# Two reorderings in a graph network kernel: the weights' low part against the scans on VectorE, and the square root against the projection's copies on ScalarE

### What does this kernel compute?

```python
edge_index = jnp.stack([src, dst])
x = x + _L0_gnn_ref(_layernorm(x, axis=-1), src, dst, ...)        # edges: attention, softmax by destination
x = x + _L0_ffn_ref(_layernorm(x, axis=-1)[None], ...)[0]         # experts
x = x + _L1_gnn_ref(_layernorm(x, axis=-1), edge_index, ...)      # messages, then sums over nodes
x = x + _L1_ffn_ref(_layernorm(x, axis=-1)[None], ...)[0]         # feed-forward for chosen rows

def _L0_gnn_ref(x, edge_src, edge_dst, W, a_src, a_dst):
    h = jnp.einsum('nf,hfo->nho', x, W)
    scores = jax.nn.leaky_relu(e_s[edge_src] + e_d[edge_dst], 0.2)
    m = jax.ops.segment_max(scores, edge_dst, num_segments=N)
    ex = jnp.exp(scores - m[edge_dst])
    denom = jax.ops.segment_sum(ex, edge_dst, num_segments=N)
    msg = (ex / jnp.maximum(denom[edge_dst], 1e-09))[:, :, None] * h[edge_src]
    return jax.nn.relu(jax.ops.segment_sum(msg, edge_dst, num_segments=N)).reshape(N, H * F_OUT)

def _L1_gnn_ref(h, ...):                       # h: rows after the layer norm
    up0, up1 = h0 @ W_up0, jnp.einsum('ncx,cd->ndx', h1, W_up1)
    m0e, m1e = ...                             # products of up[snd], the radial weights and edge_sh
    msg0, msg1 = jax.ops.segment_sum(m0e, rcv, num_segments=n), jax.ops.segment_sum(m1e, rcv, num_segments=n)
    A0, A1 = msg0 @ W_lin0, jnp.einsum('ncx,cd->ndx', msg1, W_lin1)
    vv = jnp.sum(A1 * A1, -1)
    B0, B1 = ...                               # polynomials in A0 and vv
    o0 = B0 @ WB0 + sc0; o1 = jnp.einsum('ncx,cd->ndx', B1, WB1) + sc1
    ...
```

### What was edited?

In the edge stage VectorE's list of a step had cuts, scans, normalise, low part; now it has cuts, low part, scans, normalise. In the message stage ScalarE's list ended a step with the copies of the projection (`ups`) and then the square root; now the square root comes ahead of the copies.

```diff
@@ -545,12 +545,12 @@  (VectorE, edge stage)
                     if n < EG:
                         cuts(n)
+                    if 0 <= n - 3 < GE_PIECES:
+                        low_part(n - 3)
                     if 0 <= n - 1 < EG:
                         scans(n - 1)
                     if 0 <= n - 2 < EG:
                         normalise(n - 2)
-                    if 0 <= n - 3 < GE_PIECES:
-                        low_part(n - 3)
@@ -2026,11 +2026,11 @@  (ScalarE, message stage)
                     if 0 <= n - 1 <= EG:
                         squares(n - 1)
                         weights(n - 1)
-                    if 0 <= n + 1 < EG:
-                        ups(n + 1)
                     if 0 <= n + 3 < EG:
                         act.wait_ge(stats_ready, n + 4)
                         act.activation(sd[:, (n + 3) % 4, :], mv[:, (n + 3) % 4, :, 1], ACT.Sqrt, bias=s.eps[:, 0:1]).then_inc(sd_ready, 1)
+                    if 0 <= n + 1 < EG:
+                        ups(n + 1)
                     if n - 2 == EG:
                         results(EG)
```

### Where does the old version spend its time?

The page is one execution under the profiler, slowest core; times in us unless marked ns, Lnnn a source line. Parts: engine busy times, 40 slices in busy tenths (PEclk is TensorE's granted clock), DMA queues, the critical chain, the costliest instruction groups (busy, mean ns, idle before and its releaser), DMA issues. The chain is left out here.

```text
span 3089.9 us, 54784 instructions
## 1 busy us (share of the span) xinstructions
PE 2660.3 (86%) x18588; PEld 2371.8 (77%) x18588; DVE 2157.9 (70%) x6209; ACT 1869.4 (61%) x4193; POOL 1631.4 (53%) x1578
## 2 busy tenths in 40 slices
PE   6687399569999999999996799949989646999997
PEld 5566133169999999999996577737779646999997
DVE  5688377557777777777775687749968675555664
ACT  4566267346666676767674677739968534444443
POOL 7577367767777777777773455321101005456552
PEclk8888589689999999999998899979999868999999
DMA  7987589441313332432431323227746501111110
GB/s 255 308 258 233 181 239 330 138 152 55 113 58 94 115 109 82 156 98 78 134 124 45 117 102 110 82 76 237 241 167 241 189 1 33 33 47 45 47 39 30
DMA packets 160039, 401.34 MB, mean 130 GB/s; under 512 B 65286, under 2 KB 69526, under 8 KB 156880
## 3 DMA queue, kind: packets, MB, share of 16 engines
q0 software_dynamic: 94240, 193.73, 19.6%
q1 hardware_dynamic: 64896, 182.92, 18.0%
q10 hardware_dynamic: 624, 21.19, 1.9%
HBM read 596.38 MB, written 161.70 MB: 245 GB/s over the span
## 5 line engine op out<-in xcount | busy, mean ns | idle before, releaser
L1387 PE MATMUL bank<-moe_x_high,moe_w 128*128 128x256 f32 x2752 | 501.2, 284 | 3.4 <-DVE moe_x_low L1347 1.9
L1387 PEld LDWEIGHTS bank<-moe_x_high,moe_w 128*128 128x128 f32 x2752 | 431.0, 193 | 3.9 <-DVE moe_x_low L1347 2.3
L1399 PE MATMUL bank<-moe_w,moe_h_high 128*128 128x256 f32 x1376 | 396.3, 288 | 1.5 <-DMA moe_w<-out,weights 1.5
L1387 PE MATMUL bank<-moe_x_low,moe_w 128*128 128x256 f32 x1376 | 390.3, 284 | 0.0
L1401 PE MATMUL bank<-moe_w,moe_h_low 128*128 128x256 f32 x1376 | 389.4, 283 | 0.0
L1400 PE MATMUL bank<-moe_w,moe_h_high 128*128 128x256 f32 x1376 | 389.2, 283 | 0.0
L1273 ACT ACTIVATE moe_h_raw<-bank,moe_biases 128x256 f32<-128x256 f32 x688 | 358.8, 521 | 28.5 <-PE bank L1387 28.5
L1274 ACT ACTIVATE moe_h_high<-bank,moe_biases 128x256 fp32r<-128x256 f32 x688 | 362.6, 527 | 0.0
L1359 DVE TENSOR_TENSOR moe_h_low<-moe_h_raw,moe_h_high 128x256 fp32r<-128x256 f32 x688 | 278.5, 426 | 16.6 <-ACT moe_h_high L1274 4.8
L1399 PEld LDWEIGHTS bank<-moe_w,moe_h_high 128*128 128x128 f32 x1376 | 264.0, 192 | 1.8 <-DMA moe_w<-out,weights 1.8
L1387 PEld LDWEIGHTS bank<-moe_x_low,moe_w 128*128 128x128 f32 x1376 | 265.1, 193 | 0.0
(11 more groups left out here) (413 smaller groups left out, 7998.8 us busy)
## 6 DMA issues: line engine op xcount, KB each, us to landing
rt_rows<-scratch_X SPq DMA_DIRECT2D x40, 512.0 KB, 8.4
scratch_D<-moe_zeros SPq DMA_DIRECT2D x40, 512.0 KB
ns_rows<-scratch_X SPq DMA_DIRECT2D x40, 512.0 KB, 3.4
ns_dd<-scratch_D POOLq DMA_DIRECT2D x40, 512.0 KB, 5.0
nu_rows<-scratch_X SPq DMA_DIRECT2D x40, 512.0 KB, 3.3
out<-nu_base POOLq DMA_DIRECT2D x40, 512.0 KB, 3.3
ge_whole<-in_moe_w SPq DMA_DIRECT2D x20, 512.0 KB, 3.7
rt_comp<-in_sh_row SPq DMA_DIRECT2D x80, 128.0 KB
```

Source lines behind the costliest of these rows:

```text
L1387: last = pe.matmul(bank, w1_of(k, which, c, f), xs[:, c, :], start=(c == 0 and xs is x[0] and which == 0), stop=(c == 1 and xs is x[1]))
L1399: pe.matmul(out, h[0][:, f, rows_j], w2_of(k, 0, f), start=(f == 0), stop=False)
```

### How long did it take before?

| what | value |
| --- | --- |
| time, median of 3 runs | 3096.5 us (3096.26 to 3097.51) |
| the profiled execution's own time, its span | 3091.79 us, 3089.9 us |
| busy over the whole span | TensorE 2660.3 us (86%), VectorE 2157.9 us, ScalarE 1869.4 us, GpSimd 1631.4 us |
| steady edge stage, 130 to 300 us | TensorE 137.98, VectorE 144.83, ScalarE 117.34, GpSimd 119.02 of 170 us; DMA share 0.79 |
| steady message stage, 1720 to 2000 us | TensorE 259.17, VectorE 220.10, ScalarE 212.05, GpSimd 126.76 of 280 us; granted clock 0.99 |
| waits of the edge stage, 30 to 330 us | VectorE for the load of the segment ids 33.1 us in 3 waits; ScalarE for the load of a weight piece 30.4 us in 4; GpSimd's gather for agg 18.1 us in 4 |

### What was predicted before the run?

The prediction took TensorE, which otherwise runs through, to bound the message stage, and GpSimd's issues without a stop to set the edge stage's end. Its sum was 3096.5 - 8.5 + 1.2, about 3089 us, range 3082 to 3096.

### What happened to the run time?

The edit hardly moved the run time (-0.18%).

The changed kernel takes 3088.4 us (median; 3087.03 to 3094.11) against 3095.34 us before (3090.35 to 3099.51), both in 12 runs: a ratio of 0.9982 with a 95% interval of 0.9974 to 0.9989, 0.18% faster. The forecast was 3089 us. The profiled executions are closer to each other (3090.24 and 3091.79 us) than the medians are, and what one profile shows of a stage has to be weighed with that.

What follows compares the result with a forecast made beforehand.

Steps and rivals of the forecast that it cites:

- The message stage: Message stage: with the square root ahead of the projection's copies, a net gain of 7 to 10 us.
- TensorE's wait for `bb`: Message stage, before the output product: 0.56 us a steady step; at most 0.73 us a step to win, 12.4 us.
- the copies' delay: Message stage: projection copies start after the square root, costing 0.15 to 0.31 us a step, 2.6 to 5.3 us.
- The edge stage: Edge stage: the low part ahead of scans and agg makes agg and the stage's end 1.2 us later, no gain.
- the opening one: Both stages: two engines are reordered, no instruction is added or removed, so only waits can move; no size given.
- The sum: Whole kernel: 3096.5 less 8.5 us from messages plus 1.2 us from edges, about 3089 us.
- The way to slower that the prediction named: Edge stage: shifted loads make VectorE wait once more for segment ids, messages give little: 3103 us; chance of slower 0.06.

### Why was the prediction right, and which of its terms was not?

The main cause of the gain: ScalarE's square root no longer stands behind two copies, so TensorE no longer waits 0.56 us a step for the products `bb`, and the step of the message stage falls from 15.85 to 15.20 us. With that reordering alone the kernel took 3081.9 us against 3093.5 us before (ratio 0.9967, 0.9956 to 0.9979). The other reordering takes most of it back: with the low part moved ahead of the scans and nothing else, the kernel took 3101.8 us (ratio 1.0034, 1.0021 to 1.0047). Together they leave 0.18%.

1. **The message stage: right, in mechanism and size.** The forecast was that TensorE's wait for `bb`, 0.73 us of a step with its restart, goes away, that the copies' delay takes 0.15 to 0.31 us of it back, and that 7 to 10 us remain. The step fell from 15.85 to 15.20 us, the stage by 10.0 us. The stretch from the segment sums to the output product became 4.93 us, as read from a late step that had no square root left. The delay was mis-sized: it was put at 0.15 to 0.31 us a step, but the stretch from one output product to the next sums grew by only 0.08 us, from 10.19 to 10.27 us, although the sums waited 0.19 us longer for the copies (0.52 instead of 0.33 us). So a step gained 0.65 us instead of 0.42 to 0.58 us, in about 16 steps instead of 17. VectorE's own wait for the square root shrank, from 27.4 to 10.5 us, and did not vanish.

2. **The edge stage: the term that was mis-sized.** The forecast was 1.2 us, the low part's length, because the rows `agg` come that much later and GpSimd's last wait hangs on them. That is the wrong price. The last wait did move, by 2.3 us, of which about half is the low part. VectorE also got a wait that the forecast put at nothing, for ScalarE's high part (17.1 us in 10 waits, none before); what that costs is not shown, and it is not needed for the loss, which an added maximum brought about without it. And the stage lost 9.1 us in the profile, while the edge half alone costs 0.34%, 10.5 us. The step that failed is the opening one, that only waits can move because no instruction is added or removed: GpSimd's own instructions became longer. After its last wait GpSimd issues one indirect DMA behind another to the end of the stage, so the length of each issue counts in full, and that length depends on what VectorE does meanwhile. In the three profiles with the low part behind normalise GpSimd was busy for 247.0, 248.8 and 247.0 us up to 356 us; in the three with the low part ahead of the scans for 256.3, 256.3 and 257.0 us (the last of each three with the low part in four pieces). The end of the stage scatters more than the busy time does: its last scatter came at 346.1, 348.3 and 348.6 us with the old order and at 355.3, 351.5 and 350.8 us with the new one, so the 9.1 us between two profiles hold some chance, and where the rest of the 10.5 us goes is open.

3. **What makes the issues longer: the VectorE instruction that runs beside them, and its kind matters.** An added 1.2 us maximum over two tiles of SBUF, ahead of the scans in the old order, raised GpSimd's busy time to 258.0 us and made the kernel slower (ratio 1.0036); added statistics over one tile, 1.4 us at the same place, left it at 245.0 us and the time unchanged (ratio 0.9993). In neither do the weights' stores leave earlier, so DMA traffic is not the cause. A held issue ended about 0.88 us after the end of the VectorE work that held it: 2.07 us instead of 1.00 us for one that began with a low part. The Trainium skill, page "SBUF — State Buffer", section "SBUF: two separate sides", says that VectorE and GpSimd share a pair of ports as an exclusive lock, and that a VectorE operation takes it in a 2-port performance mode or, only against a GpSimd operation that reads SBUF, with two SBUF inputs. These runs agree in that the maximum held issues and the statistics did not (258.0 against 245.0 us); whether an issue reads SBUF, no run here shows. That it is the second tile that counts is not shown either, since the maximum also writes far more than the statistics, and reading two tiles is not needed for a hold. In the trace of before, the experts' stage has an instruction that reads one tile and writes 512 columns (L1328); of the 32 issues that began while it ran, 31 ended 0.86 to 0.87 us after its end, wherever they had begun. The longest:

```profile
1188.72 0.42 DVE L1328 TENSOR_SCALAR moe_low<-moe_y 128x512 f32<-128x512 f32 x1
1188.80 1.21 POOL L1169 DMA_INDIRECT moe_tab<-scratch_moe_table,entries  x1 [0.30 <-issue]
```

4. **Why the old place is cheaper is not shown.** There the low part follows two other instructions that read two tiles, and an issue that began 0.02 us after it took 1.00 us; ahead of the scans, an issue that began 0.02 us after it took 2.07 us. Over the whole stage, of the issues that began beside a low part 1 of 11 took over 1.3 us at the old place and 12 of 17 at the new one. One reading is that GpSimd's issues, 1.3 us apart, fall into step with VectorE's run of instructions of 1.2 us and get in at their seams, while a lone instruction meets them anew; that is argued, not shown. Against a simple form of it stands the run with the low part in four pieces: pieces without a gap held an issue for as long as one instruction did (2.26 us), and GpSimd stayed at 257.0 us of busy time.

5. **The sum was right in part by luck.** The forecast gave 8.5 us of gain less 1.2 us. Measured alone, the halves are 10.2 us of gain and 10.5 us of loss, which add up to nothing, while both together gained 0.18%, 5.6 us. Against the message half alone, the edge half costs 4.6 us by the ratios and 6.5 us by the medians (3088.4 against 3081.9 us). The runs of the kernel before scatter from 3086 to 3104 us and the intervals are some 4 us to each side, so whether the halves add up is not settled. The forecast gave 0.63 to a faster kernel and 0.31 to one within 0.2%; what came, 0.18%, is the second, because the loss in the edge stage was underrated. The way to slower that the prediction named, one more wait of VectorE for the segment ids, did not come: there were three such waits before and after.

### What carries over to other kernels?

Where an engine issues DMAs without a stop to the end of a stage, the length of its own instructions is the price to watch, and moving work on another engine can change it; compare busy time for the same count of instructions, not only waits. A short operation that starts another engine's chain belongs ahead of copies whose readers have slack, and a late step that lacks the operation shows beforehand what its removal from the path is worth. When a change has two halves, time them apart: here one hid most of the other, and the message half alone is the better kernel.

### What was not expected of the hardware?

An indirect DMA issued by GpSimd in the edge stage took 1.0 us beside VectorE's statistics and up to 2.07 us beside a 1.2 us VectorE instruction that reads two tiles of SBUF. In the experts' stage a 0.42 us instruction that reads one tile held issues as well, the longest for 1.21 us. In the meetings shown here the held issue ended 0.87 to 0.90 us after the instruction. Cutting the 1.2 us instruction into four that follow each other without a gap did not let the issue in earlier: it took 2.26 us and ended 0.88 us after the last piece. Whether a gap, or an instruction of another kind, between the pieces would let it in was not tried.
